# A Mamba-style scan with low-rank adapters: the stack of high and low rows made by transposes on chip

### What does this kernel compute?

```python
# c = x @ W + (x @ loraA[id1]) @ loraB[id1]
# selective scan over the 64 steps, 16 states per channel
xp = c @ x_proj_w.T                      # 32 dt inputs, 16 B, 16 C
dt = softplus(dt_in @ dt_proj_w.T + b)
h  = exp(dt * A) * h + dt * B * c        # per channel and state
y  = sum_n h * C + D * c
x  = x + y
# f = x @ W2.T + bias2 + (x @ lora2A[id2].T) @ lora2B[id2].T
# four experts of rank 16, top 2 of 4 by a softmax over router logits of f
x  = x + sum_e gate_e * (f @ A_e.T @ B_e.T) * 4
```

### Which lines change?

The dt*x operand no longer leaves the chip. GpSimd makes dt*x, ScalarE writes its rounded high part twice and GpSimd the low part once into `HL`, TensorE transposes pieces of 96 columns (high, low, high of 32 tokens), and ScalarE copies them to `stacked`, 96 partitions. B gets matching rows. Loops over groups are written out, so that the job table can differ in the first, the last but one and the last group; a job can be cut into pieces of its k range; `cond`, `dtz` and `x1T` fill 512 columns for two channel blocks; `x1` and adapters have more buffers, and adapters are loaded two groups ahead. A few small jobs are merged.

```diff
 JOBS = {
-    (3, 0): [("x1T", 0), ("x1T", 1), ("dtxT", 4), ("dtz", 5)],
-    (3, 1): [("cond", 2)],
-    (3, 3): [("cond", 3)],
+    (3, 0): [stack(8), job("cond", 4, "A", (5, 7)), stack(9)],
+    (3, 1): [job("h2T", 0, "Y"), job("cond", 4, "A", (7, 8)), job("cond", 5, "A", (0, 1)), job("dtz", 3, "Y")],
+    (3, 2): [job("cond", 5, "A", (1, 4)), job("mid2", 0, "B")],
+    (3, 3): [job("cond", 5, "A", (4, 8)), job("gate", 0, None)],
...
 def groups(eng, body):
-            body(0)
-            with eng.Fori(1, GROUPS - 1) as G:
-                body(G)
-            body(GROUPS - 1)
+            for g in range(GROUPS):
+                body(g, g % 2)
...
-            def put_stack(g, i):
-                t, par = K * g + i, i % 2
-                for hl, made in enumerate([hi_made, taken["dtxT"]]):
-                    wait_alone(sp_e, sp_passed, made, t + 1, stack_in[par], 32 * (K // 2 * g + i // 2))
-                    sp_e.dma_start(parts_scratch[par, hl].rearrange("p a t -> a p t"),
-                                   parts[:, hl, :].bitcast(fp32)).then_inc(parts_out, 16)
-                wait_alone(sp_e, sp_passed, parts_out, 32 * (t + 1), dBx_full, UNITS * (t - 1))
-                for hl in range(2):
-                    sp_e.dma_start(
-                        stack[64 * hl:64 * (hl + 1), par, :, :, :].bitcast(fp32).rearrange("p a tt d -> p (a tt d)"),
-                        parts_scratch[par, hl].rearrange("p a t -> p (a t)").unsqueeze(0).to_broadcast([2, QT, P // QT * T]))\
-                        .then_inc(stack_in[par], 16)
...
+            def make_low(G, i):
+                pool.wait_ge(hi_made, K * G + i + 1)
+                pool.tensor_tensor(HL[:, :, 1, :].bitcast(fp32), dtx[:, :].rearrange("p (q t) -> p q t", q=NQ),
+                                   HL[:, :, 0, :].bitcast(fp32), ALU.subtract).then_inc(lo_made, 1)
...
+            def make_high(G, i):
+                t = K * G + i
+                act.wait_ge(dtx_made, t + 1)
+                wait(act, full["stack"], 2 * t)
+                act.activation(HL[:, :, 0:3:2, :], dtx[:, :].rearrange("p (q t) -> p q t", q=NQ).unsqueeze(2).to_broadcast([P, NQ, 2, Q]),
+                               ACT.Copy).then_inc(hi_made, 1)
...
+                elif name == "stack":
+                    pe.wait_ge(lo_made, K * g + i // 2 + 1)
+                    for a in range(NQ // 2):
+                        part = HL[:, NQ // 2 * (i % 2) + a, :, :].bitcast(fp32).rearrange("p h t -> p (h t)")
+                        last = tr(psum[0:ROWS, P * a:P * (a + 1)], part, P)
...
                 elif name == "xr":
-                            last = mm(psum[0:64, 0:T], GAs[:, a, k, :], xT[:, b, k, :], k == 0 and n == 0, k == K - 1 and n == 2)
+                            last = mm(psum[:, 0:T], GAs[:, k, :, :].rearrange("p a r -> p (a r)"), xT[:, b, k, :],
+                                      k == 0 and b == 0, k == K - 1 and b == 1)
...
             def b_times_dtx(G, j, un):
-                        last = mm(o, stack[:, j % 2, q % 4, q // 4, :],
-                                  Bd[:, q, HS * half:HS * (half + 1), :].rearrange("p n t -> p (n t)"),
-                                  True, True, skip_group_check=True)
+                    last = mm(o, stacked[0:ROWS, j % 2, q, :], Bd[0:ROWS, q, HS * half:HS * (half + 1), :], True, True)
...
             def body(G, par):
...
+                        if (j, un) == (2, 0) and two_more:
+                            load_lora_a(G + 2)
...
+                        if (j, un) == (6, 0) and two_more:
+                            load_lora_b(G + 2)
```

More of the change, by code:

```diff
@@ L69 @@
[L69 to L81, removed]
@@ L82, with job, stack @@
-OF_PREVIOUS = {"mid", "h2T", "mid2", "gate", "gm", "out"}
-OF_NEXT = {"xT", "GAs", "xr", "cond", "xproj", "Bst"}
+OF_PREVIOUS = {"x1T", "FB", "A2T", "mid", "h2T", "mid2", "gate", "gm", "out"}
+OF_NEXT = {"cond", "xproj", "Bst"}
+OF_AFTER_NEXT = {"xT", "GAs", "xr"}
+def job(name, i, bank, ks=None, ahead=None):
+    if ahead is None:
+        ahead = -1 if name in OF_PREVIOUS else 1 if name in OF_NEXT else 2 if name in OF_AFTER_NEXT else 0
+    return name, i, bank, ks, ahead
+def stack(i):
+    return job("stack", i, "Y")
@@ new lines @@
+FIRST = {at: [q for q in JOBS[at] if q[4] >= 0 and (q[0] != "cond" or q[4] == 2)] for at in JOBS}
+for _i in range(4):
+    FIRST[0, _i].append(job("xT", _i, "AB"[_i % 2], ahead=1))
+FIRST[0, 2].append(job("GAs", 0, None, ahead=1))
+FIRST[1, 0].append(job("xr", 0, "B", (0, 4), ahead=1))
+FIRST[1, 1].append(job("xr", 0, "B", (4, 8), ahead=1))
+for _n in range(2 * K):
+    _q = FIRST[(6 + _n) // 4, (6 + _n) % 4]
+    _q.insert(min(1, len(_q)), job("cond", _n // 2, "A", ((0, 4), (4, 8))[_n % 2]))
@@ new lines @@
+SIXTH = {at: [q for q in JOBS[at] if q[4] < 2] for at in JOBS}
+FINAL = {at: [q for q in JOBS[at] if q[4] < 1 and not (q[0] == "dtz" and q[1] >= K // 2) and not (q[0] == "stack" and q[1] >= 2 * K)]
+         for at in JOBS}
+for _at, _q in (((4, 1), job("x1T", 0, "A", ahead=0)), ((4, 3), job("A2T", 0, "A", ahead=0)), ((5, 1), job("FB", 0, "A", ahead=0)),
+                ((5, 2), job("x1T", 1, "A", ahead=0)), ((7, 0), job("x1T", 2, "B", ahead=0)), ((7, 0), job("mid", 0, "A", (0, 2), 0)),
+                ((7, 1), job("mid", 0, "A", (2, 4), 0)), ((7, 2), job("mid", 0, "A", (4, 6), 0))):
+    FINAL[_at].append(_q)
@@ L151, in layer_kernel @@
         Du = sb("Du", [P, 4, T])
-        parts = sb("parts", [P, 2, T], fr)
-        stack = sb("stack", [P, 2, P // QT, TT, P], fr)
+        HL = sb("HL", [P, NQ, 3, Q], fr)
+        stacked = sb("stacked", [P, 2, NQ, P], fr)
         dA = sb("dA", [P, NDA, GB_ * HS * STEPS])
@@ L164, in layer_kernel @@
         b_raw = h[0:1, 0, :]
-        b_part = [stack[0:1, i, :, :, :].rearrange("p a tt d -> p (a tt d)") for i in range(2)]
+        b_part = [Bd[0:1, 2 * i:2 * i + 2, :, :].rearrange("o q n t -> o (q n t)") for i in range(2)]
         G_n = h[0:EM + E, 1, :]
@@ L229, in nth, with jobs_of, ended_at, ended_before @@
             return per_group.get(name, 1) * G + i + 1
[L231 to L242, removed]
+        def jobs_of(G, par, j, un):
+            table = {0: FIRST, GROUPS - 2: SIXTH, GROUPS - 1: FINAL}.get(G, JOBS)
+            for name, i, bank, ks, ahead in table[j, un]:
+                yield name, i, G + ahead, (par + ahead) % 2, yp[j % 2] if bank == "Y" else None if bank is None else jb["AB".index(bank)], bank, ks
+        def ended_at(G, par, j, un):
+            for name, i, g, gpar, psum, bank, ks in jobs_of(G, par, j, un):
+                if ks is None or ks[1] == K:
+                    yield name, i, g, gpar, psum
+        def ended_before(G, par, j, un):
+            if un:
+                return ended_at(G, par, j, un - 1)
+            if j:
+                return ended_at(G, par, j - 1, UNITS - 1)
+            if G == 0:
+                return ()
+            return ended_at(G - 1, 1 - par, K - 1, UNITS - 1)
         def groups(eng, body):
-            body(0)
-            with eng.Fori(1, GROUPS - 1) as G:
-                body(G)
-            body(GROUPS - 1)
+            for g in range(GROUPS):
+                body(g, g % 2)
         x_tok = x.rearrange("b s d -> (b s) d").rearrange("(g tt p) d -> g p tt d", tt=TT, p=P)
@@ L385, in _, with body @@
                 load_W(1, o)
-            def body(G):
-                last = isinstance(G, int) and G == GROUPS - 1
-                first = isinstance(G, int) and G == 0
+            load_lora_a(1)
+            load_lora_b(1)
+            def body(G, par):
+                last = G == GROUPS - 1
+                first = G == 0
+                two_more = G + 2 < GROUPS
                 for j in range(K):
@@ L397, in body @@
                                 load_xres(G - 1, K - 1, t - 1)
[L398 to L405, removed]
+                        if (j, un) == (0, 1) and not first:
+                            spread_c(G, UNITS - 1)
+                        if (j, un) == (2, 0) and two_more:
+                            load_lora_a(G + 2)
                         if (j, un) == (3, 2):
                             load_lora2(G)
-                        for name, i, g in jobs_of(G, j, un):
-                            if name == "dtxT":
-                                put_stack(g, i)
+                        if (j, un) == (6, 0) and two_more:
+                            load_lora_b(G + 2)
+                        for name, i, g, gpar, psum in ended_at(G, par, j, un):
                             if name == "Bst":
@@ L414, in body @@
                                 load_W(g, i + 2)
-                            if name == "cond" and i + 2 >= K:
+                            if name == "cond" and i + 2 >= K and g + 1 < GROUPS:
                                 load_W(g + 1, i + 2 - K)
@@ L451, in _ @@
             step(pool.memset(own_batch[:, :], 1.0))
-            v = own_batch[:, :].rearrange("p (b t) -> p b t", b=GB_)
```

(149 more changed lines are left out.)

499 lines of the change are left out of this document (243 added, 256 removed).

### Where does the old version spend its time?

How to read it: one execution, slowest core, us unless ns; L and a number is a source line. 1 busy time by engine, 2 the same in 40 slices (tenths; PEclk the granted TensorE clock), 3 DMA queues, 4 the chain that set the end, 5 groups by cost and what they waited for, 6 DMA issues and landing times.

```text
span 1885.7 us, 21191 instructions
## 1 busy us (share of the span) xinstructions
PE 1069.4 (57%) x6360; PEld 922.2 (49%) x6360; DVE 824.2 (44%) x757; ACT 651.0 (35%) x1634; POOL 678.6 (36%) x350
## 2 busy tenths in 40 slices
PE   5925555476536645557644764555654674546435
PEld 4624444455436544455544554544653564535434
DVE  2234335354345433654345543535435453365444
ACT  3323334324334324323333332432433442433331
POOL 1023335234343333434334433523434333353343
PEclk9956777678768777677777777767876777776667
DMA  8652342324332242323424234232433234221210
GB/s 196 229 138 70 98 124 69 77 79 141 93 90 58 99 132 86 89 73 103 112 77 110 71 116 125 70 79 76 141 92 92 56 105 127 85 76 47 59 45 34
DMA packets 151484, 180.87 MB, mean 96 GB/s; under 512 B 81353, under 2 KB 122313, under 8 KB 142926
## 3 DMA queue, kind: packets, MB, share of 16 engines
q1 hardware_dynamic: 143758, 172.10, 31.9%
q10 hardware_dynamic: 7616, 7.34, 1.7%
HBM read 145.72 MB, written 33.69 MB: 95 GB/s over the span
## 4 chain that ended last, share of the span: by engine, by line
DMA 42%; SPq 16%; PE 15%; issue 15%; POOL 5%; DVE 5%; ACT 3%; POOLq 0%; DVEq 0%; ACTq 0%
DMA stack<-parts_scratch 18%; DMA parts_scratch<-parts 14%; SPq L269 9%; PE jb L887 8%; DMA xres<-in_x 5%; POOL hC L485 4%; DMA out<-obuf 4%; PE yp L1020 3%; PE dBx L887 3%; SPq L268 2%; DVE h L861 2%; SPq L306 2%; SPq L301 1%; PE jb L891 1%; ACT dA L523 1%
## 5 line engine op out<-in xcount | busy, mean ns | idle before, releaser
L485 POOL TENSOR_TENSOR hC<-h,Cb 128x1024 f32<-128x1024 f32 x256 | 630.2, 2463 | 1027.6 <-DVE h L861 884.9
L861 DVE TENSOR_TENSOR_SCAN h<-dA,dBx 128x1024 f32<-128x1024 f32 x256 | 583.5, 2282 | 675.4 <-PE dBx L887 612.4
L887 PE MATMUL dBx<-Bd,stack 128*128 128x256 f32 x1024 | 232.2, 360 | 603.3 <-DMA stack<-parts_scratch 569.7
L887 PEld LDWEIGHTS dBx<-Bd,stack 128*128 128x128 f32 x1024 | 179.6, 244 | 647.7 <-issue 462.6
L523 ACT ACTIVATE dA<-dt,negA 128x252 f32<-128x252 f32 x1024 | 420.2, 493 | 50.4 <-DVE h L861 50.3
L1020 PE MATMUL yp<-ident,hC 128*128 128x128 f32 x2048 | 344.8, 325 | 10.7 <-DVE x L688 8.4
L1020 PEld LDWEIGHTS yp<-ident,hC 128*128 128x128 f32 x2048 | 298.9, 170 | 11.4 <-issue 8.6
L887 PE MATMUL jb<-xT,Wst 128*128 128x256 f32 x1536 | 215.7, 301 | 49.5 <-DVE obuf L807 44.7
L887 PEld LDWEIGHTS jb<-xT,Wst 128*128 128x128 f32 x1536 | 203.9, 206 | 57.8 <-DVE obuf L807 49.6
L550 ACT ACTIVATE x1T<-jb 128x256 f32<-128x256 f32 x64 | 23.9, 384 | 601.7 <-PE jb L891 601.5
L548 ACT ACTIVATE parts<-jb 128x256 fp32r<-128x256 f32 x64 | 24.4, 382 | 225.1 <-PE jb L891 223.1
(11 more groups left out here) (111 smaller groups left out, 819.8 us busy)
## 6 DMA issues: line engine op xcount, KB each, us to landing
Wst<-W_scratch SPq DMA_DIRECT2D x58, 1024.0 KB, 17.0
stack<-parts_scratch SPq DMA_DIRECT2D x128, 256.0 KB
parts_scratch<-parts SPq DMA_DIRECT2D x128, 128.0 KB
Cb<-c_scratch SPq DMA_DIRECT2D x32, 512.0 KB, 18.7
W_scratch<-Wst SPq DMA_DIRECT2D x8, 1024.0 KB, 5.7
xres<-in_x SPq DMA_DIRECT2D x64, 128.0 KB, 11.7
out<-obuf SPq DMA_DIRECT2D x32, 256.0 KB, 2.5
xin<-in_x ACTq DMA_DIRECT2D x28, 256.0 KB, 14.7
```

Of the source, the lines that this page charges most:

```text
L485: pool.tensor_tensor(hC[:, un % NHC, :].rearrange("p (n b t) -> p b n t", n=HS, b=2), h[:, un % NH, :].rearrange("p (b n t) -> p b n t", n ...
L861: dve.tensor_tensor_scan(h[:, un % NH, :], dA[:, half % NDA, UNIT * p:UNIT * (p + 1)], dBx[un % 2][:, :], 0.0, ALU.mult, ALU.add).then_inc ...
L887: return pe.matmul(o, lhsT, rhs, start=start, stop=stop, **kw)
```

### What were the times without the change?

| what | value |
|---|---|
| median of the runs | 1876.38 us |
| span of the profiled execution | 1885.7 us |
| TensorE matmul busy | 1069.4 us, 57% |
| TensorE weight load busy | 922.2 us, 49% |
| VectorE busy | 824.2 us, 44% |
| GpSimd busy | 678.6 us, 36% |
| ScalarE busy | 651.0 us, 35% |
| granted TensorE clock, slices | 0.6 to 0.9, mostly 0.7 or 0.8 |
| DMA | 180.87 MB, 151484 packets, mean 96 GB/s |
| one scan / one product by C | 2282 ns / 2463 ns, 256 of each |
| first scan starts / last product by C ends | 115.8 us / 1859.6 us |

### What was predicted before the run?

The prediction took the HBM round trip to bound the kernel before, and the engines together after: 110 + 64 x 16 + 26 = 1,160 us, range 1,070 to 1,290 us.

### Faster or slower?

New time over old: 0.577, so faster.

The changed kernel takes 1086.16 us (median of 4 runs, 1084.3 to 1089.61); the kernel before took 1878.57 us in its runs beside it. The ratio is 0.577, 95% interval 0.575 to 0.579. The profiled execution of the changed kernel has a span of 1082.5 us.

The account below looks back on a forecast made before the run.

Parts of the forecast that it names:

- What bounded the kernel: Where the change acts: data going out to HBM and back bounds, not an engine; DMA 42% of the chain of waits.
- The traffic on the queue: Loads of xres (5% of the chain) and 1 MB W pieces: called for late, but their queue loses most of its traffic.
- The sum: Whole kernel: 110 before the first scan, 64 steps of 16 us, 26 after the last scan, 1,160 us.
- the step was mis-sized: Each of 64 steps: VectorE 12.3 us, TensorE 13 to 14 us, taken as 16 us because both wait for each other.
- Added work: Per step: eight transposes for two, net about 0.8 us on TensorE; GpSimd gains about 0.7 us; ScalarE about even.
- The granted clock: TensorE's clock, 0.75 before the change: a lower granted clock would push a step to 18 us.
- half clock throughout: Strongest way to end slower: TensorE's 13.5 us step doubles to 27 us, whole 1,900 us; little chance seen, slower 0.02.

### Why was the prediction right, and where its reasons fell short?

**The main cause.** The kernel before lost its time in one transfer of the round trip: the broadcast load of the dt*x rows from HBM. It had the replication by 2 as its slowest dimension and kept about 2 of 16 DMA engines busy (mean share 0.15 at 54 GB/s in the last 6 us of a wait for it), so that a pair of loads landed after 15.3 to 16.7 us. TensorE waited 569.7 us for it, and other transfers came late, 1 MB pieces of W after 17.0 us. The changed kernel is 792 us faster, and 626 us of that come with the stack made on chip, without the trip. In the old kernel, with the round trip kept and this load alone cut into four of 32 rows each, the time was 1303.39 us, 570 us less. In the changed kernel, a waited-for round trip of the old sizes cost 105 us with 32 rows outermost in its loads and 621 us (1707.03 us) with the broadcast of 2 outermost. That it is two engines is read from the mean share; no row tells the engines apart.

**What bounded the kernel: right.** The forecast read the chain of waits (42% DMA, the stack's load and the store foremost) and TensorE's 569.7 us of waiting, and said that an engine was not the limit. After the change, DMA is 2% of the chain. It took the length of a trip to HBM for its cost, however, and did not ask why two loads of 256 KB take over 15 us in a kernel whose DMA queue is at 0.32 of 16 engines. With the same bytes in loads of another shape the old kernel was 570 us faster, and removing the trip as well, with the old job table, only another 49 us (1254.04 us). The forecast time did not suffer, because the change removed the trip whatever its cost came from; to that extent the right time was luck.

**The traffic on the queue: the step that missed.** The forecast had xres and the W pieces land in time because "the queue they share loses most of its traffic". They did land in time, in 5.0 us for 1 MB of W in place of 17.0 us, but for another reason. Traffic fell from 180.87 MB to 130.36 MB, only 28%. In the old kernel with all 180.68 MB kept and the load cut into four, W pieces landed in 5.1 us as well; in the changed kernel with the trip put back in its old shape, at 180.73 MB, they took 16.5 us. Loads with the broadcast of 2 outermost, in the same queue, delayed them, not the sum of bytes.

**The sum: the step was mis-sized.** The forecast was 110 + 64 x 16 + 26 = 1,160 us. The trace has 101 us to the first scan, 64 steps of 15.0 us, and 24 us behind the last scan: 1,082 us. The 16 us gave 1.04 us a step too much, 67 us of the 78 us. TensorE is busy (919.7 - 79.3 - 20.7) / 64 = 12.8 us a step, just below the 13 to 14 us forecast, and the gaps are 2.2 us, against 2 to 3. (79.3 us and 20.7 us are its busy time before 115 us and after 1,050 us, so the quotient is near, not exact.)

**Added work.** The net cost of the transposes was forecast as 0.8 us a step: 504 transposes of 96 columns are 87.6 us busy, those of the old kind 35.1 us, so 0.8 us. GpSimd's subtraction was taken as 0.7 us and has a median of 745 ns but a mean of 961 ns. ScalarE was said to lose about as much as it gains; its busy time rose from 651.0 us to 702.3 us. What that costs was not tried.

**The granted clock: no brake.** The forecast feared a step of 18 us if the clock stayed at 0.75, and, at worst, half clock throughout. The mean over the profiled execution was 0.93. In the kernel before, the clock stood at 0.50 of full speed, 1.2 GHz, in stretches where TensorE had just been idle (698 to 704 us, behind idle time since 691 us). The mean clock rose and fell with the shape of the loads alone: in the old kernel from 0.75 to 0.87 with the load cut into four, where the same 6,360 matmuls took 973.9 us in place of 1069.4 us, and in the changed kernel with a round trip from 0.91 to 0.78 with the broadcast of 2 outermost. So the low clock of before followed from the waits, and went up when they went. The rows from which the forecast took TensorE's step, 714 to 720 us, ran at a granted clock of 1.00.

**What the other parts brought.** With the stack on chip alone, in the old table and loop and with late adapter loads, the kernel took 1254.04 us. The table with pieces, 512-column pairs, early adapters and written-out groups together bring the other 168 us; which of them does was not tried. Nor is it settled what sets the 15.0 us step now. Without one of three parts of the base product in groups 1 to 7 TensorE was busy 47 us less and the kernel took 1072.1 us, 14 us less; with most of GpSimd's subtraction left out it took 1071.45 us, 15 us less.

### What carries over to other kernels?

When the chain of waits names a transfer, compare its landing time with its bytes, and look at the mean DMA share in a stretch where nothing else was issued (a share of 0.12 to 0.15 would be about two engines of 16). Look up, too, what is still in flight in that stretch. Try a large dimension outermost on both sides (32 rows here), and put a replication factor of 2 inside or in separate transfers; that edit of a few lines took 570 us off the old kernel, and staying on chip took only 49 us more. Here such a transfer also delayed others issued behind it, so late landings elsewhere can be a symptom.

### What did the runs show of the hardware that was not expected?

- Two 256 KB loads with a broadcast of 2 as slowest dimension ran at a mean share of 0.14 to 0.15 and 53 to 54 GB/s, and landed after 12.6 us with one 128 KB load and a pair of stores issued behind them; loads to the same 32 partitions, with the same bytes but 32 rows outermost, landed in 3.8 us (1707.03 us against 1190.71 us for the kernel). The narrow ones read rows of 8 KB there, the others of 4 KB; in the kernel before, narrow loads with rows of 4 KB took 15.3 us or more. What the store to HBM, whose slowest dimension was 4, costs by its shape was not tried: a pair of 128 KB landed in 4.2 us with little else under way and in 17.4 us behind such narrow loads.
- Transfers issued after such a load were late: 1 MB of W landed in 17.0 us with it and in 5.1 us with the same bytes in four loads; 128 KB of xres took 11.7 us and 4.6 us. Issuing could be held up as well: in the changed kernel with the narrow loads, two stores took 1.28 us to issue at 715.54 us, and 11.54 us at 727.87 us, behind loads, a piece of W and three more transfers.
- TensorE's clock in the kernel before: mean 0.87 from 688 to 698 us, where TensorE's matmuls ended near 691 us, and 0.50 (1.2 GHz) from 698 to 704 us, in which it did nothing. A group of four matmuls that took 0.72 us at 715.67 us, in a busy stretch at a granted clock of 1.00, took 1.22 us at the start of the work behind that wait:

```profile
704.96 1.22 PE L887 MATMUL dBx<-Bd,stack 128*128 128x256 f32 x4 [14.01 <-DMA stack<-parts_scratch]
```

- Two engines at 85% and 67% of the span were both worth cutting: 47 us less on TensorE gave 14 us, 31 us less on GpSimd (with TensorE 12 us less busy as well) gave 15 us.
